# Negated maxima from VectorE, and their split into three parts on GpSimd

## The edit

VectorE's reductions of sweep 1 write the negated maximum (`negate=True`), and the two halves of `mx_pair` are joined with a minimum instead of a maximum. The split into three parts leaves VectorE: GpSimd does it with four operations, in the same item of the plan, after a new semaphore `mx_ready` and after the transposed rows of the hand-over before were copied out (`mT_ready`). The plan's costs follow: a "max" item costs VectorE .25 instead of 1.1 and GpSimd 1.5, and the job "mT" is due after GpSimd. As the plan walks in modelled time, the order of many items behind changes with it.

```diff
 DVE_STEP = {"ln1a": 2.0, "ffn": .75, "ln2a": 2.0, "q": 1.25, "kv": 1.0, "proj": .75,
-            "ln3a": 2.0, "ffn3": .8, "mT": .3, "sel": 1.3, "yT": .75, "max": 1.1}
+            "ln3a": 2.0, "ffn3": .8, "mT": .3, "sel": 1.3, "yT": .75, "max": .25}
-POOL_STEP = {"ln1a": 5.4, "ln2a": 4.1, "ln3a": 5.4, "q": 1.2}
+POOL_STEP = {"max": 1.5, "ln1a": 5.4, "ln2a": 4.1, "ln3a": 5.4, "q": 1.2}
...
-        done = self.on_dve(self.dve, DVE_STEP["max"]) + .1
+        done = self.on_pool(self.on_dve(self.dve, DVE_STEP["max"]) + .1, POOL_STEP["max"]) + .1
...
                 v.tensor_reduce(dst, s1p[n % 3][:, 0:heads * width].rearrange("p (e w) -> p e w", e=heads),
-                                axis=AX.X, op=ALU.max).then_inc(s1_free, 1)
+                                axis=AX.X, op=ALU.max, negate=True).then_inc(s1_free, 1)

             def max_parts(u, part):
                 m = u % 2
-                dot(chain)
-                dve.wait_ge(chain, seen(chain))
                 if part:
-                    linked(v.tensor_tensor(mx[:, m, 1, :, :], mx_pair[:, m, 0, :, :],
-                                           mx_pair[:, m, 1, :, :], ALU.max))
...
-                linked(v.tensor_scalar(parts[:, 0, :, :, :], largest, -1.0, None, ALU.mult))
-                linked(v.scalar_tensor_tensor(rest[:, :, :, :], largest, -1.0, parts[:, 0, :, :, :],
-                                              ALU.mult, ALU.subtract))
-                linked(v.tensor_copy(parts[:, 1, :, :, :], rest[:, :, :, :]))
-                v.tensor_tensor(parts[:, 2, :, :, :], rest[:, :, :, :], parts[:, 1, :, :, :], ALU.subtract
-                                ).then_inc(m_ready, 1)
+                    dot(chain)
+                    dve.wait_ge(chain, seen(chain))
+                    v.tensor_tensor(mx[:, m, 1, :, :], mx_pair[:, m, 0, :, :], mx_pair[:, m, 1, :, :], ALU.min
+                                    ).then_inc(mx_ready, 1)
+                else:
+                    dot(mx_ready)
...
+            def max_parts(u, part):
+                m = u % 2
+                if part == 2:
+                    negative, parts, rest = mx[:, m, :, :, :], m_parts, m_rest
...
+                if splits[0]:
+                    pool.wait_ge(mT_ready, splits[0])
+                splits[0] += 1
+                pool.wait_ge(mx_ready, splits[0])
+                g.tensor_copy(parts[:, 0, :, :, :], negative).then_inc(pool_chain, 1)
+                pool.wait_ge(pool_chain, seen(pool_chain))
+                g.tensor_tensor(rest[:, :, :, :], negative, parts[:, 0, :, :, :], ALU.subtract).then_inc(pool_chain, 1)
+                pool.wait_ge(pool_chain, seen(pool_chain))
+                g.tensor_copy(parts[:, 1, :, :, :], rest[:, :, :, :]).then_inc(pool_chain, 1)
+                pool.wait_ge(pool_chain, seen(pool_chain))
+                g.tensor_tensor(parts[:, 2, :, :, :], rest[:, :, :, :], parts[:, 1, :, :, :], ALU.subtract
+                                ).then_inc(m_ready, 1)
...
             for item in start + plan:
+                if item[0] == "max":
+                    max_parts(*item[1:])
```

More of the change, by code:

```diff
@@ L505, in macaron_program @@
         pv_done, o_taken, o_seen, yT_ready = sem("pv_done"), sem("o_taken"), sem("o_seen"), sem("yT_ready")
-        m_ready, mT_ready, out_ready = sem("m_ready"), sem("mT_ready"), sem("out_ready")
+        mx_ready, m_ready, mT_ready, out_ready = sem("mx_ready"), sem("m_ready"), sem("mT_ready"), sem("out_ready")
         chain, pool_chain, fill_ready = sem("chain"), sem("pool_chain"), sem("fill_ready")
@@ L1015, in sweep1_max @@
                 v.tensor_reduce(dst, s1p[n % 3][:, 0:heads * width].rearrange("p (e w) -> p e w", e=heads),
-                                axis=AX.X, op=ALU.max).then_inc(s1_free, 1)
+                                axis=AX.X, op=ALU.max, negate=True).then_inc(s1_free, 1)
             def max_parts(u, part):
                 m = u % 2
-                dot(chain)
-                dve.wait_ge(chain, seen(chain))
                 if part:
-                    linked(v.tensor_tensor(mx[:, m, 1, :, :], mx_pair[:, m, 0, :, :],
-                                           mx_pair[:, m, 1, :, :], ALU.max))
-                if part == 2:
-                    largest, parts, rest = mx[:, m, :, :, :], m_parts, m_rest
-                else:
-                    largest = mx[:, m, part:part + 1, :, :]
-                    parts, rest = m_parts_half, m_rest_half
-                linked(v.tensor_scalar(parts[:, 0, :, :, :], largest, -1.0, None, ALU.mult))
-                linked(v.scalar_tensor_tensor(rest[:, :, :, :], largest, -1.0, parts[:, 0, :, :, :],
-                                              ALU.mult, ALU.subtract))
-                linked(v.tensor_copy(parts[:, 1, :, :, :], rest[:, :, :, :]))
-                v.tensor_tensor(parts[:, 2, :, :, :], rest[:, :, :, :], parts[:, 1, :, :, :], ALU.subtract
-                                ).then_inc(m_ready, 1)
+                    dot(chain)
+                    dve.wait_ge(chain, seen(chain))
+                    v.tensor_tensor(mx[:, m, 1, :, :], mx_pair[:, m, 0, :, :], mx_pair[:, m, 1, :, :], ALU.min
+                                    ).then_inc(mx_ready, 1)
+                else:
+                    dot(mx_ready)
             do("ln1a", 0)
@@ L1094, in inverse_deviation @@
                                 ).then_inc(rstd_ready[n], 1)
+            splits = [0]
+            def max_parts(u, part):
[3 more added lines that the diff above has]
+                else:
+                    negative = mx[:, m, part:part + 1, :, :]
+                    parts, rest = m_parts_half, m_rest_half
+                if splits[0]:
[10 more added lines that the diff above has]
+                                ).then_inc(m_ready, 1)
             g.memset(ones16[:, :], 1.0).then_inc(fill_ready, 1)
```

## What the kernel has to compute

```python
def _L0_attn_ref(x, Wc_down, Wq_up, Wkv_up, Wc_proj):
    latent = x @ Wc_down
    q = (latent @ Wq_up).reshape(Bsz, Tlen, N_HEAD, HEAD_DIM)
    kv = latent @ Wkv_up
    k, v = (kv[..., :HEAD_DIM], kv[..., HEAD_DIM:])
    att = jnp.einsum('bthd,bsd->bhts', q, k) * scale
    att = jnp.where(causal[None, None], att, -jnp.inf)
    att = jax.nn.softmax(att, axis=-1)
    y = jnp.einsum('bhts,bsd->bthd', att, v).reshape(Bsz, Tlen, C)
    return y @ Wc_proj

x = x + 0.5 * _L0_ffn_ref(_layernorm(x, axis=-1), w_freq_real, w_freq_imag, bias)
x = x + _L0_attn_ref(_layernorm(x, axis=-1), Wc_down, Wq_up, Wkv_up, Wc_proj)
x = x + 0.5 * _L0_ffn_ref(_layernorm(x, axis=-1), w_freq_real, w_freq_imag, bias)
```

## Where the time went without the edit

| what | value |
|---|---|
| median of three timed runs | 639.36 us (635.91 to 642.02) |
| device time of the profiled execution | 643.32 us |
| span of the profiled execution, first to last instruction | 641.2 us |
| mean granted TensorE clock | 0.949 of full speed |
| busy share PE, DVE, ACT, POOL | 94%, 78%, 60%, 14% |

### One profiled run, no edit

The page is one execution under the profiler, slowest core; times in us unless marked ns, Lnnn a source line. Parts: engine busy times, 40 slices in busy tenths (PEclk is TensorE's granted clock), DMA queues, the critical chain, the costliest instruction groups (busy, mean ns, idle before and its releaser), DMA issues.

```text
span 641.2 us, 13530 instructions
## 1 busy us (share of the span) xinstructions
PE 604.1 (94%) x5249; PEld 336.3 (52%) x5249; DVE 501.0 (78%) x1306; ACT 382.5 (60%) x834; POOL 89.7 (14%) x311
## 2 busy tenths in 40 slices
PE   7687999999999999989999699999999999999897
PEld 6563755645454556544455365545454645453347
DVE  4662999998999989884999569999988989887113
ACT  2324146576777676744776367676766776676651
POOL 4111111200011304200011212300002020001100
PEclk8777999999999999995999879999999999999789
DMA  5011210011010110011010100001010100000000
GB/s 173 7 39 65 81 37 1 4 62 41 1 39 2 40 42 3 19 62 40 2 40 1 40 26 17 3 29 68 25 38 4 55 1 19 3 2 2 18 1 17
DMA packets 16978, 18.68 MB, mean 29 GB/s; under 512 B 2427, under 2 KB 14555, under 8 KB 16915
## 3 DMA queue, kind: packets, MB, share of 16 engines
q1 hardware_dynamic: 16243, 17.47, 8.1%
q10 hardware_dynamic: 672, 0.36, 0.2%
HBM read 11.90 MB, written 5.24 MB: 27 GB/s over the span
## 4 chain that ended last, share of the span: by engine, by line
PE 78%; ACT 7%; DVE 7%; DMA 4%; issue 2%; SPq 1%; POOL 0%; ACTq 0%; DVEq 0%
PE o_ps L764 21%; PE s1p L714 19%; PE st L738 18%; ACT probs L858 5%; PE st L742 4%; PE misc L644 4%; PE s1p L717 4%; PE st L750 3%; DMA q_sb<-mT 3%; DVE mx_pair L1015 2%; DVE mx L1015 1%; ACT z L840 1%; PE misc L639 1%; DMA wkv<-in_w_kv 1%; PE misc L674 1%
## 5 line engine op out<-in xcount | busy, mean ns | idle before, releaser
L858 ACT ACTIVATE probs<-st 128x512 f32<-128x512 f32 (+2 forms) x640 | 308.7, 564 | 164.1 <-PE st L742 105.8
L1015 DVE TENSOR_REDUCE mx_pair<-s1p 128x1 f32<-128x512 f32 (+3 forms) x432 | 261.5, 663 | 47.7 <-PE s1p L714 34.3
L738 PE MATMUL st<-q_sb,k_sb 75*128 75x512 bf16 (+3 forms) x768 | 221.7, 336 | 14.6 <-DMA q_sb<-mT 9.4
L714 PE MATMUL s1p<-k_sb,q_sb 72*128 72x512 bf16 (+3 forms) x768 | 223.2, 337 | 6.0 <-issue 3.4
L764 PE MATMUL o_ps<-probs,v_sb 128*32 128x512 f32 (+3 forms) x1536 | 151.5, 514 | 0.0
L738 PEld LDWEIGHTS st<-q_sb,k_sb 75*128 75x128 bf16 x768 | 75.8, 100 | 89.3 <-ACT probs L858 35.0
L714 PEld LDWEIGHTS s1p<-k_sb,q_sb 72*128 72x128 bf16 x768 | 74.8, 101 | 90.9 <-DVE mx_pair L1015 34.2
L1015 DVE TENSOR_REDUCE mx<-s1p 128x2 f32<-128x256 f32 (+2 forms) x192 | 104.3, 594 | 13.2 <-PE s1p L717 11.8
L742 PE MATMUL st<-causal,ident 128*128 128x128 bf16 x512 | 103.6, 226 | 0.0
L717 PE MATMUL s1p<-ident,causal 128*128 128x128 bf16 x512 | 101.2, 224 | 0.0
L764 PEld LDWEIGHTS o_ps<-probs,v_sb 128*32 128x32 f32 x1536 | 41.1, 112 | 71.1 <-issue 63.0
(11 more groups left out here) (115 smaller groups left out, 362.5 us busy)
## 6 DMA issues: line engine op xcount, KB each, us to landing
q_sb<-q_parts_dram SPq DMA_DIRECT2D x31, 288.0 KB
q_parts_dram<-q_parts SPq DMA_DIRECT2D x24, 128.0 KB
x_sb<-in_x SPq DMA_DIRECT2D x8, 256.0 KB, 4.8
out<-out_sb SPq DMA_DIRECT2D x8, 256.0 KB, 2.3
q_sb<-mT SPq DMA_DIRECT2D x14, 24.0 KB
const<-in_consts SPq DMA_DIRECT2D x1, 320.0 KB, 5.0
q_sb<-q_parts SPq DMA_DIRECT2D x5, 32.0 KB
q_sb<-q_parts ACTq DMA_DIRECT2D x4, 32.0 KB
```

The source lines that it names most:

```text
L714: last = mm(ps[:, e * width:(e + 1) * width], queries[:, h0 + e, at:at + P], k_sb[0:ROWS, b, lo:lo + width], start=True, stop=not diagonal)
L738: last = mm(ps[:, e * w:(e + 1) * w], k_sb[0:ROWS_MAX, b, P * ki:P * ki + P], q_sb[0:ROWS_MAX, slot, c, h0 + e, first:BLK], start=True, st ...
L858: nc.scalar.activation(probs[:, s % PROBS, h0:h0 + per, 0:w], st[n % 3][:, 0:per * w].rearrange("p (e w) -> p e w", e=per), ACT.Exp, scale ...
L1015: v.tensor_reduce(dst, s1p[n % 3][:, 0:heads * width].rearrange("p (e w) -> p e w", e=heads), axis=AX.X, op=ALU.max).then_inc(s1_free, 1)
```

## A guess before measuring

PE sets the pace, with VectorE close behind, and two late `mT` DMAs cost time: 643.3 - 20.6 (holes) - 0.8 (relief) + 0.5 (GpSimd's split) = 622.4 us, less half of 4.0 us gives 620 us, range 610 to 637.

## Timing with the edit

New time over old: 0.9671, so faster.

The changed kernel takes 619.4 us (median of 4 runs, 615.29 to 620.52) beside 640.22 us for the kernel before on the same chip (4 runs, 635.91 to 642.02): a ratio of 0.9671, 95% interval 0.9614 to 0.9727. Six more runs later gave 616.01 us, ratio 0.9628 (0.9593 to 0.9663). The forecast was 620 us. The profiled executions, 643.32 us before and 615.29 us after, are 28.0 us apart, more than the medians (20.8 us): the one was the slowest of its runs, the other the fastest. The traces are therefore read for places, and the medians for sums.

What follows compares the result with a forecast made beforehand.

Steps and rivals of the forecast that it cites:

- The two holes: PE's standstills for the `mT` rows at units 6 and 8, with half clock after, would go: 20.6 us saved.
- VectorE's share of 91%: VectorE's busy share from 128 to 272 us; staying there behind the holes limits savings to 9.2 and 10.3 us.
- Why the rows were late: SyncE's `mT` rows of units 6 and 8 sat behind 288 KB query loads: 8.54 and 8.25 us from issue to tile.
- VectorE's relief: Split leaves VectorE, 0.83 us at each of 18 hand-overs; only the one at 112 us counted, 0.8 us saved.
- GpSimd's split: Four operations of 0.26 us plus links, 1.36 us; parts 0.5 us later, charged once at unit 0.
- The negated output: Negating VectorE's sweep-1 reductions adds no instruction and costs 0; other end 0.06 us each.
- The new hole at unit 8: Rival, 0.20: later loads of units 8 and 9 make PE wait at unit 8, 8 to 9 us lost, 629 us.
- Nothing gained: Rival, 0.12: two new waits of the old size elsewhere give all the gain back, 640 us.
- VectorE as the bound (606 us): Rival, 0.05: VectorE set the pace after all, so all 15 us of its relief come on top.
- The split that is too slow: Rival, 0.07: GpSimd takes 1.27 us an operation, blocking TensorE's transpose 3.8 us at 18 places; 680 us.
- The sum: Whole kernel: 643.3 - 20.6 - 0.8 + 0.5 = 622.4 us, less half of 4.0 us above the median: 620 us.
- What would show it: Signs: no `mT` wait above 1 us, clock 1.00 from 80 to 580 us, DVE busy down 14 to 16 us.

Runs made afterwards that it cites:

- rows_first: Kernel before, with SyncE's load of unit 8 moved behind the rows of unit 6 and that of unit 11 behind those of unit 8; 620.78 us, ratio 0.9688.
- fill_holes: Kernel before, with 20 and 25 unused TensorE filler steps ahead of the first sweep-2 tiles of units 6 and 8; 632.02 us, ratio 0.9867.
- dve_busy: Changed kernel with four useless VectorE operations behind each hand-over of the maxima; 621.53 us, ratio 0.9707.
- plan_only: Kernel before with only the plan's costs changed, so new order but old split on VectorE; 621.39 us, ratio 0.9705.
- split_only: The whole change except the plan's three lines, so new arithmetic in the old order; 639.96 us, ratio 0.9983.
- longer_split: Changed kernel with four useless copies added to GpSimd's split, 1.16 us more until the parts are ready; 626.69 us, ratio 0.978.
- with eight: Changed kernel with eight useless VectorE operations behind each hand-over of the maxima; median 649.66 us, ratio 1.0142.

## Looking back

### Why the prediction was right, and where it was not

*The two holes, 20.6 us.* Right, and shown by itself: the exchange of two items gave 20.6 us, with 17.1 to 23.0 by the interval of its ratio. The composition was mis-sized in one term. The prediction had 9.4 us of standstill and 12.4 us of clock, and held their sum down to 20.6 by VectorE's share of 91%. The marks of rows_first and fill_holes give 9.8 and 9.5: the standstill was right, the clock's part 3 us too high. VectorE's share behind the two hand-overs did come out as assumed, 92% and 90% (19.34 and 18.97 of 21 us). The two holes cost 19.3 us in the traces and 20.6 by the medians, so that the agreement to the decimal is luck. Why the clock's part is less than half of its two stretches is not shown.

*Why the rows were late.* Here a step fails in its words: "the three rows sat behind two transfers of queries" on one queue. They did, but on another queue they were as late. What counts is the load under way; that it holds engines which both transfers use is inferred. The order in time, which the prediction counted on, is the right remedy; another queue is none.

*VectorE's relief, 0.8 us.* Too small: 4 to 6 us, an estimate from the marks of dve_busy and plan_only, and 2 to 5 us by the medians. The prediction counted only the one split that stood on the chain, at 112 us; in the traces the relief adds up over the hand-overs, some 0.2 to 0.3 us at each. In the old order, split_only, the 1.1 us of its ratio can't be told from none. Per hand-over the forecast held: from the marker to the next reduction it takes 0.21 us now and took 1.10, 0.89 us less where 0.83 was reckoned, as the timeline of VectorE at unit 6 shows:

```profile
270.80 0.06 DVE L889 MEMSET dve_dot<- 1x1 f32 x1
270.92 0.18 DVE L1024 TENSOR_TENSOR mx<-mx_pair 128x16 f32<-128x16 f32 x1
271.01 3.40 DVE L1015 TENSOR_REDUCE mx<-s1p 128x2 f32<-128x256 f32 x7
```

Busy time fell by 12.4 us, a little less than the 14 to 16 us expected, since the gaps between linked operations never counted as busy.

*GpSimd's split.* 0.21 and 0.245 us an operation, where 0.26 was interpolated; the parts are ready 1.56 us after the marker in unit 6 (270.80 to 272.36), where 1.65 was reckoned:

```profile
272.12 0.24 POOL L1107 TENSOR_TENSOR m_parts<-m_rest,m_parts 128x32 bf16<-128x32 f32 x1
```

That this costs next to nothing rests on the plan, which puts the transpose later: 0.3 us of waits with it, 2.7 us in split_only without. By the rule of half VectorE's speed for two inputs, from the Trainium skill's "GPSIMD Engine Reference", section "Elementwise — side-by-side cycle accounting", the subtraction would take 0.38 us, an estimate from VectorE's 0.19. It takes 0.245 us here, 1.3 times VectorE's. At this size the measurement decides against the factor of two.

*The negated output, 0.* Right: the costliest reductions take 663 ns before and after.

*The rivals.* The new hole at unit 8 did not come: the stores went out at 282.32 and the loads at 288.98, 6.7 us later, as reckoned (6.4), and PE had no wait for them. Nothing gained, and VectorE as the bound (606 us): neither. The split that is too slow did not come, since an operation costs about a fifth of the wide one (0.21 and 0.245 of 1.27 us); longer_split shows the price is real all the same. Beyond the reserve of 0.6 us a place, each further microsecond would cost about 18 us, an estimate from the 18 places.

*The sum.* 622.4 against the profiled execution, less half of the 4.0 us by which that lay above its median. The later medians of before, 641.4 and 641.1 us over 13 runs each and 641.0 over 11, bear the half out. The total is 0.6 us above the first median of the changed kernel and 4.0 us above the second, on the side of the relief that was put too low.

*What would show it.* No wait for `mT` above 1 us: so it is. The clock at 1.00 in every stretch from 80 to 580 us: true but for 392 to 400 us (0.75 and 0.82) and 576 to 580 us (0.79), two places that the prediction did not look at. In the trace of rows_first, with the exchange alone, the clock is 1.00 from 80 to 560 us, so the first of them seems to come with the rest of the new plan.

### What to carry to other kernels

When a small transfer on the path is late, look at what large transfer was started just before it, and put it ahead in time; another queue didn't help here. A standstill of PE of 4 to 5 us cost about twice that here, because the clock fell behind it. When a change alters both the arithmetic and the numbers of a planner, run each half alone before giving either the credit. Where an effect is no larger than the spread of the medians, compare the same products in two traces.

### What was not expected of the hardware

A load of 288 KB twice over kept only about three of 16 DMA engines' worth busy (17.9%), and a 24 KB transfer on another queue still alternated with it packet by packet, 18 of each in a microsecond.

VectorE's load has a knee: the first 13.0 us of extra busy time (488.6 to 501.6) cost 2 to 6 us, the next 19.2 us (to 520.8, in the profiled execution) cost 28 us, more than themselves. PE's waits for `mx` rose from 5.0 to 16.8 us between the two traces, and the mean clock of an execution fell from 0.97 to 0.98 with four operations to 0.94 to 0.96 with eight.

How the clock answers to a standstill of about 1 us differs from one execution to the next. The changed kernel's stretch from 348 to 364 us, in the execution of 615.29 us and in one of 619.8 us:

```profile
348.00:364.00 16.00, 14.86 (x111) 6.53 (x110) 14.63 (x33) 11.23 (x27) 3.94 (x15) 1.00 0.09 27
```

```profile
348.00:364.00 16.00, 15.10 (x102) 6.06 (x100) 12.15 (x33) 9.77 (x23) 3.97 (x15) 0.80 0.09 27
```

PE stands still for 1.1 and 0.9 us, and the clock's mean is 1.00 in the one and 0.80 in the other. A mean of 0.80 is 6.4 of the 16 us at half clock, about 3.2 us of work lost, most of the 4.5 us between the two. So a hole need not be as long as those of the prediction to cost time; what decides in such a case is left open.
